# Three tables instead of two (or one) looked up by one-hot matmuls in a DLRM tower

**Profiler page.** The page is one execution under the profiler, slowest core; times in us unless marked ns, Lnnn a source line. Parts: engine busy times, 40 slices in busy tenths (PEclk is TensorE's granted clock), DMA queues, the critical chain, the costliest instruction groups (busy, mean ns, idle before and its releaser), DMA issues.

```text
span 1143.8 us, 12921 instructions
## 1 busy us (share of the span) xinstructions
PE 639.5 (56%) x5008; PEld 573.2 (50%) x5008; DVE 252.0 (22%) x681; ACT 184.3 (16%) x598; POOL 467.4 (41%) x497
## 2 busy tenths in 40 slices
PE   2207366293662936539274482835729266393698
PEld 2106166193551926429273382824729156291597
DVE  2006023041130402204031140311404013040232
ACT  1004021030110202002020120201203021020232
POOL 6770714607245071541706327073360723617100
PEclk9658568597685967759576595866958569595698
DMA  5530301303122030220302203031130311303100
GB/s 150 177 103 8 105 28 55 88 1 101 38 63 80 5 106 28 73 69 15 104 18 83 60 28 104 6 95 47 37 101 0 105 37 49 89 14 104 31 1 1
DMA packets 28811, 68.86 MB, mean 60 GB/s; under 512 B 11579, under 2 KB 12347, under 8 KB 28539
## 3 DMA queue, kind: packets, MB, share of 16 engines
q0 software_dynamic: 23520, 64.26, 19.7%
q1 hardware_dynamic: 5270, 4.31, 1.2%
HBM read 68.52 MB, written 0.01 MB: 60 GB/s over the span
## 4 chain that ended last, share of the span: by engine, by line
PE 46%; issue 25%; another core or an unknown queue 22%; DVE 3%; ACT 2%; POOL 1%; DMA 1%; SPq 0%; ACTq 0%; DVEq 0%
PE ring_ps L399 20%; PE ring_ps L380 9%; PE feat_ps L433 9%; PE ring_ps L353 3%; PE hid_ps L447 2%; DVE squares L630 1%; POOL rows L333 1%; PE hid_ps L455 1%; PE feat_ps L423 1%; PE ring_ps L476 1%; ACT blocks L550 0%; ACT feats L650 0%; ACT turned L537 0%; DVE hot_part L586 0%
## 5 line engine op out<-in xcount | busy, mean ns | idle before, releaser
L333 POOL DMA_INDIRECT rows<-in_table,rows_now x490 | 466.7, 952 | 596.3 <-PE ring_ps L399 448.7
L399 PE MATMUL ring_ps<-turned 128*128 128x128 f32 x2048 | 252.4, 283 | 45.0 <-DVE blocks L550 41.1
L380 PE MATMUL ring_ps<-ident,rows 128*128 128x128 f32 x980 | 167.1, 305 | 192.1 <-issue 171.2
L399 PEld LDWEIGHTS ring_ps<-turned 128*128 128x128 f32 x2048 | 244.2, 199 | 53.0 <-DVE blocks L550 42.8
L380 PEld LDWEIGHTS ring_ps<-ident,rows 128*128 128x128 f32 x980 | 128.4, 156 | 223.1 <-issue 214.0
L433 PE MATMUL feat_ps<-feats,w_sb 128*128 128x128 f32 x480 | 100.9, 363 | 172.0 <-issue 120.3
L433 PEld LDWEIGHTS feat_ps<-feats,w_sb 128*128 128x128 f32 x480 | 91.5, 275 | 178.8 <-issue 125.3
L353 PE MATMUL ring_ps<-one_hot,hot_part 125*128 125x128 bf16 x1056 | 78.2, 227 | 50.6 <-issue 50.1
L550 DVE COPY blocks<-ring_ps 32x256 f32<-32x256 f32 x128 | 53.0, 414 | 223.8 <-PE ring_ps L399 162.4
L353 PEld LDWEIGHTS ring_ps<-one_hot,hot_part 125*128 125x128 bf16 x1056 | 64.8, 101 | 61.2 <-issue 61.1
L541 DVE COPY turned<-ring_ps 128x18 f32<-128x18 f32 (+10 forms) x196 | 31.3, 167 | 263.9 <-remote 135.6
(11 more groups left out here) (37 smaller groups left out, 150.1 us busy)
## 6 DMA issues: line engine op xcount, KB each, us to landing
rows<-in_table,rows_now POOLq DMA_INDIRECT x490
hot_rest<-in_table SPq DMA_DIRECT2D x2, 1000.0 KB
w_sb<-in_W_top SPq DMA_DIRECT2D x1, 1024.0 KB
w_sb<-in_W_top SPq DMA_DIRECT2D x1, 512.0 KB
picked<-in_dense_ctx SPq DMA_DIRECT2D x16, 8.0 KB
ids_all<-in_ids SPq DMA_DIRECT2D x1, 238.0 KB, 2.7
starts_sb<-in_starts SPq DMA_DIRECT2D x1, 224.0 KB, 2.8
ids_all<-in_ids SPq DMA_DIRECT2D x1, 34.0 KB, 1.8
```

Source lines behind the costliest of these rows:

```text
L333: pool.indirect_dma_start(rows[u][:, k, :], None, table, bass.IndirectOffsetOnAxis(ap=rows_now[:, u, k:k + 1], axis=0),).then_inc(rows_lan ...
L380: turned_row = pe.transpose(bank[c][:, (k + hot) % FG, :], rows[u][:, k, c * P:(c + 1) * P], ident[:])
L399: last = pe.matmul(product, x, x, start=(c == 0), stop=(c == DC - 1))
```

**Old kernel.**

| what | value |
|---|---|
| timed, median of 3 runs | 648.47 us (646.94 to 648.69) |
| span of the profiled execution | 1143.8 us (a time without the profiler is not given for that execution) |
| TensorE busy, share of the span, matmuls | 639.5 us, 56%, 5008 |
| GpSimd busy, share, instructions | 467.4 us, 41%, 497 |
| VectorE busy, share | 252.0 us, 22% |
| ScalarE busy, share | 184.3 us, 16% |
| mean granted TensorE clock | 0.728 |

**Task.**

```python
# 32 tables of 1000, 1250 or 12500 rows x 256 floats; ids (2048, 32); dense_ctx (2048, 16)
e = jnp.stack([tbl_0[ids[:, 0]], ..., tbl_31[ids[:, 31]]], axis=1)   # 2048 x 32 x 256
dots = jnp.einsum('bnd,bmd->bnm', e, e)
z = dots[:, iu, ju]                                # the 496 pairs i < j
h = jnp.concatenate([z, dense_ctx], axis=1)        # 2048 x 512
h = jnp.maximum(h @ W_top1 + b_top1, 0.0)          # 512 -> 512
h = jnp.maximum(h @ W_top2 + b_top2, 0.0)          # 512 -> 256
y = h @ W_top3                                     # 256 -> 1
```

**Patch.** All inner tiles and tiles 1 and 14 look up three tables; the first and the last tile stay without any. The float32 load buffer holds one table and is used three times, each load after the split of the table before; the one-hot array has one copy instead of two, with three fields (384 columns) in each of its eight parts. The splits move to other uses of tile 0.

```diff
--- before.py
+++ after.py
@@ -43,10 +43,10 @@
 P = 128
 SQ = 32
 FG = 4
-HOT = 2
-HOTS = (2, 1)
-HOTS_FIRST = (0, 2)
-HOTS_LAST = (2, 0)
+HOT = 3
+HOTS = (3, 3)
+HOTS_FIRST = (0, 3)
+HOTS_LAST = (3, 0)
 PARTS = 3
 RING = 3
 
@@ -178,10 +178,10 @@
         b1_sb = sb("b1_sb", [P, C1])
         b2_sb = sb("b2_sb", [P, C2])
         ident = sb("ident", [P, P])
-        hot_rest = sb("hot_rest", [VP, HOT, VC, D])
+        hot_rest = sb("hot_rest", [VP, VC, D])
         hot_part = sb("hot_part", [VP, PARTS, HOT, VC, D], BF16)
         hot_ids = sb("hot_ids", [P, HOT])
-        one_hot = sb("one_hot", [VP, 2, VC, HOT, P], BF16)
+        one_hot = sb("one_hot", [VP, VC, HOT, P], BF16)
         row_int = sb("row_int", [VP, VC], I32)
         row_no = sb("row_no", [VP, VC])
 
@@ -265,7 +265,7 @@
             body(STEPS - 1, False, True)
 
         N_WEIGHTS = 5
-        SPLIT_USES = (1, 4, 6, 7)
+        SPLIT_USES = (1, 2, 4, 5, 7, 8)
 
         MLP_USES = {"feature": 0, "layer1": 2, "layer2": 4, "layer3": 6}
         MLP_USES_LAST = {"feature": 1, "layer1": 3, "layer2": 5, "layer3": 7}
@@ -281,7 +281,10 @@
 
             for h in range(HOT):
                 sp.wait_ge(rows_landed[0][h], 16 * FG)
-                sp.dma_start(hot_rest[:, h, :, :], table[first_row[h]:first_row[h] + V, :].rearrange("(p c) d -> p c d", c=VC)).then_inc(tables_landed[h], 16)
+                if h:
+
+                    sp.wait_ge(parts_made_dve, 2 * h)
+                sp.dma_start(hot_rest[:], table[first_row[h]:first_row[h] + V, :].rearrange("(p c) d -> p c d", c=VC)).then_inc(tables_landed[h], 16)
             sp.wait_ge(rows_landed[0][4], 16 * FG)
             sp.dma_start(w1_sb[:], w1.rearrange("(c p) n -> p c n", p=P)).then_inc(weights_landed, 16)
             sp.dma_start(w2_sb[:], w2.rearrange("(c p) n -> p c n", p=P)).then_inc(weights_landed, 16)
@@ -351,7 +354,7 @@
                     for v in range(VC):
                         for part in range(PARTS):
                             pe.matmul(bank[:, h, :], hot_part[:, part, h, v, c * P:(c + 1) * P],
-                                      one_hot[:, u, v, h, :], start=(v == 0 and part == 0),
+                                      one_hot[:, v, h, :], start=(v == 0 and part == 0),
                                       stop=(v == VC - 1 and part == PARTS - 1))
 
             def turn(i, u, first, last, use, w):
@@ -574,16 +577,15 @@
 
                 dve.wait_ge(ids_turned, n)
                 for v in range(VC):
-                    last = dve.tensor_scalar(one_hot[:, slot, v, :, :], ids_ps[:], row_no[:, v:v + 1], None, ALU.is_equal)
+                    last = dve.tensor_scalar(one_hot[:, v, :, :], ids_ps[:], row_no[:, v:v + 1], None, ALU.is_equal)
                 last.then_inc(one_hot_made, 1)
 
             def split(k):
 
 
-                part, h = divmod(k, HOT)
-
+                h, part = divmod(k, 2)
                 dve.wait_ge(parts_made_act, k + 1)
-                dve.tensor_tensor((hot_rest[:, h], hot_part[:, 2, h])[part], hot_rest[:, h], hot_part[:, part, h],
+                dve.tensor_tensor((hot_rest[:], hot_part[:, 2, h])[part], hot_rest[:], hot_part[:, part, h],
                                   ALU.subtract).then_inc(parts_made_dve, 1)
 
 
@@ -662,13 +664,12 @@
 
             def split(k):
 
-                part, h = divmod(k, HOT)
+                h, part = divmod(k, 2)
                 if part == 0:
                     act.wait_ge(tables_landed[h], 16)
                 else:
-
-                    act.wait_ge(parts_made_dve, h + 1)
-                act.copy(hot_part[:, part, h], hot_rest[:, h]).then_inc(parts_made_act, 1)
+                    act.wait_ge(parts_made_dve, 2 * h + 1)
+                act.copy(hot_part[:, part, h], hot_rest[:]).then_inc(parts_made_act, 1)
 
             def body(i, first, last):
                 for u in range(2):
```

**After the run.** The edit cost 6.0% of the run time.

| | us, median | ratio to before (95%) |
|---|---|---|
| kernel before | 647.7 (644.4 to 648.7) | |
| changed kernel | 686.1 (682.9 to 688.2) | 1.060 (1.057 to 1.063) |

The change made the kernel 38 us slower; 632 us had been forecast. The trace of the changed kernel is not stretched as the first one of the kernel before was: its execution took 682.9 us and its span is 681.1 us. That second trace is the one to compare with.

The account below looks back on a forecast made before the run. The prediction took gathers to bound the kernel before: 615 us plus start, tail and landing, 641 of 648.5. Removing 20 gathers saves 25 us, giving 623; TensorE, binding the middle tiles, adds 8 to 12: 632 us, between 622 and 647.

Parts of the forecast that it names:

- bound by its gathers: Whole kernel before: GpSimd starts a gather every 1.26 us, 490 of them, about 615 us of the 648.5 us timed.
- the 20 removed gathers: GpSimd's path: 20 gathers fewer at 1.255 us each, 25 us less, so 623 us if nothing else binds.
- the bound of the middle tiles: 14 middle tiles: TensorE, slack before, becomes the bound at 38 to 38.5 us against 36.4 us of gathers.
- a tile of TensorE: Inner tile with three look-ups: about 37.2 us of TensorE work, 38 to 38.5 us with the one-hot stall.
- The stall for the longer one-hot instructions: Each tile: VectorE's one-hot instructions take about 5 us, delaying turn 7's copy that dot 3 needs; 1 to 1.5 us.
- some 25 us in sum: Over the 14 middle tiles, TensorE falls some 25 us behind.
- the 8 to 12 us that it added for TensorE: Kernel end: comes some 8 to 12 us after what the gathers alone would give.
- 10 won back: Last tile, with 32 gathers and no look-up: TensorE wins back about 10 us.
- the single load buffer acts in tile 0, where nothing waits for the tables yet: Tile 0, table loads: the single load buffer was given no cost in the sum.
- its strongest way to the slower side: TensorE's tile costs 39.5 us or more through lower clock or slower issue, about 652 us; chance of slower 0.13.

Follow-up runs that it names:

- second trace: The kernel before, unchanged, run once more for another trace because its first was stretched to 1143.8 us; 643.7 us in its single run, span 641.8 us.

**Why the prediction was wrong.**

The prediction took the kernel before to be bound by its gathers: right. Traced again in 641.8 us, GpSimd issues one every 1.25 us to the end and waits 0.6 us in all for TensorE, while TensorE waits 89 us for rows.

It gave the 20 removed gathers 25 us: near in size, and real only when TensorE keeps up. With TensorE's loop written out and a landing place for each table the last gather starts 20.0 us sooner than in the kernel before (5 us go to slower gathers beside the table loads), and the kernel took 627.4 us against 647.5.

It said that TensorE becomes the bound of the middle tiles: right. The chain of waits of the changed kernel is 72% TensorE, and GpSimd waits 45 us for it.

It gave a tile of TensorE 38 to 38.5 us: too much. Without a jump it is 36.8 us. Layer 1 takes 3.57 us, not the 4.84 us of the stretched trace: there the granted clock was 0.50 (1.2 GHz) for the first 2.5 us of it and 1.00 (2.4 GHz) after. The stall for the longer one-hot instructions (607 ns against 474 ns each) was forecast at 1 to 1.5 us a tile and is 1.0 us. Against 36.3 us of gathers that leaves TensorE 0.5 us a tile behind, where the forecast had some 25 us in sum, so nearly all of the 8 to 12 us that it added for TensorE should have fallen away. (Its own terms, 25 us behind and 10 won back, give 15 us and not 8 to 12.) That 632 us lie near the 627.4 us of the kernel without its two other costs is in part luck: the 5 us too much for the gathers and the 8 to 12 us too much for TensorE have opposite signs.

The first step that failed is "the single load buffer acts in tile 0, where nothing waits for the tables yet". ScalarE and VectorE wait for the tables in tile 0 (ScalarE 33.0 us), in order with the moves that TensorE needs, and each load waits for the split of the table before. The first look-up starts at 90.0 us instead of 56.7. With the loads side by side it starts at 68.5 us, and the kernel takes 661.7 us instead of 686.1. The same single buffer with the old look-ups, where gathers are the bound, costs nothing: 647.1 us.

The second is a term that the sum did not have: the jump at the end of TensorE's step. In the changed kernel the step is too long to be kept (the instruction queue moves 61 packets instead of 14), and its instructions are fetched again in each step. After each of the five jumps back TensorE stands for about 4.3 us, and then its granted clock is 0.50 (1.2 GHz) for some microseconds: 21.6 us of standing and 12 us of slower matmuls, 33.7 us in sum. With the loop written out and all else as it is there is neither, and the kernel takes 648.8 us, 37 us less. The prediction named a lower granted clock or slower issue of more matmuls as its strongest way to the slower side, as a cost spread over all tiles that would end at about 652 us. Both exist, but only behind a jump: between 100 and 640 us the clock is 1.00 everywhere else, and a matmul of a look-up takes 56 ns.

So the main cause of the 38 us loss: the look-ups made TensorE the bound, and then two costs that slack would hide reached the end, the refetched step (37.3 us less with TensorE's loop written out) and the late tables (24.4 us less with a buffer for each table). Together, 58.7 us taken off by removing both, they outweigh the 20 us that fewer gathers bring. Neither would have sufficed for this result alone; with either one removed the kernel is at 649 or 662 us.

That refetching is what the jump costs is borne out by the instruction queue. Between 202 and 523 us, four steps, it moved 36 packets in the changed kernel, 9 in each, and none in the kernel before. With one of the three parts of each look-up left out (682 listed matmuls in a step in place of 778) it moved none in that stretch either, the gaps were gone and the time was 625.0 us. In that run TensorE's work is shorter too, 34.1 us a tile, so its time alone would not prove it; its equal distances across the jumps do. Why the limit lies where it does was not tried; the runs put it between 682 and 778 listed matmuls.

The Trainium skill, page "Runtime: NRT & Kernel Launch", section "Instruction fetch mechanics", says that instructions are fetched in 16 KiB blocks and that a taken branch whose target is not held forces a fetch before work goes on. The trace agrees: the 36 packets are 0.59 MB, 16 KB each, and the gap stands right behind the jump, where two or three of a step's nine packets fall within 9 us. The same section says that only two such blocks are held; for TensorE here that doesn't fit: by 0.77 MB for the 5942 listed matmuls of the written-out kernel, 130 bytes each, a step of 682 is about 89 KB (my estimate), and it was repeated without gaps. The section also gives TensorE 128 KiB, which is above both this and the 101 KB (my estimate) of the step of 778 that was fetched again, so that figure is not a safe limit for a loop body. The nine packets of a step are 147 KB, more than its own 101 KB; what else they bring stays open.

**What to carry to other kernels.**

Before moving work to an engine that has slack, list what this slack hides: late starts, jumps, waits in other engines' order. When the engine becomes the bound, all of them are paid. Count with them what a standing TensorE loses afterwards: here some 4.3 us of idle time at a jump cost 1.7 to 3.0 us more at half the granted clock. Check the size of a loop body whenever work is added to it: the instruction queue's packets on the page (14 against 61 here) tell whether the loop is fetched again, and writing the loop out is then a cheap cure. And where an engine waits in order for a load, everything behind this wait is late too, even if it needs nothing of the load.

**What the runs showed of the hardware that was not expected.**

- A jump back of TensorE cost nothing in steps of 638 and 682 listed matmuls and 6.2 to 7.7 us in a step of 778. Part of it is idle time (3.9 to 4.8 us, in two pieces with four matmuls between them). The rest is the granted clock, which was 0.50 (1.2 GHz) behind each of these idle times: 140 matmuls took 9.4 to 10.6 us instead of 7.8 us.
- 0.77 MB of instructions (47 packets, nearly all for TensorE's written-out loop) caused no issue gap before any matmul from 100 us on, while TensorE took 56 ns for a matmul of a look-up.
- Loading one table of 1 MB beside the gathers took 13 to 18 us, and with three loads side by side one gather took 12.24 us to land, against a median of 2.8 us.
- The first trace of the kernel before spans 1143.8 us, the second 641.8 us, with the same instructions. Single durations mostly agree; a run of matmuls that lay partly in a stretch with the granted clock at 0.50 (layer 1, 4.84 against 3.57 us) does not.
